# One transposed column a maximum in the first attention, with the residual, key-bias and load orders around it changed

### What is the reference?

```python
# _ln, _layernorm: normalise over the last axis (with gain and bias in _ln)
def block_a(x):                                    # 16 heads, head size 16, one key and value head
    h = _ln(x, ln1_g, ln1_b)
    q = (h @ wq + bq).reshape(B, S, 16, 16)
    k, v = split(h @ wkv + bkv)
    probs = softmax(where(causal, einsum('bshd,btd->bhst', q, k) * 16 ** -0.5, lowest))
    x1 = einsum('bhst,btd->bshd', probs, v).reshape(B, S, 256) @ wo + bo + x
    h = _ln(x1, ln2_g, ln2_b)
    return gelu(h @ wfc + bfc) @ wproj + bproj + x1        # inner size 1024
def ffn(x):                                        # weights rounded to 8-bit floats, inner size 768
    return (silu((x @ q8(gate_w)) * gate_scale) * ((x @ q8(up_w)) * up_scale)) @ q8(down_w) * down_scale
def block_b(x):                                    # one head of size 256, no mask
    q, k, v = split(x @ w_qkv.T + b_qkv)
    return (softmax(q @ k.T / 16) @ v) @ w_out.T + b_out

x = x + block_a(_layernorm(x))
x = x + ffn(_layernorm(x))
x = x + block_b(_layernorm(x))
x = x + ffn(_layernorm(x))
```

### What was edited?

- Load: the weights and tables are issued once both halves of x are in, and not after the first half.
- Maxima: two to four pairs of heads form a unit. A unit's maxima lie side by side in one 32-column group and are turned by one transpose (7 in all, where there were 16). Each pair's copy out of PSUM then multiplies the turned block by a column that is -1 in the pair's own two rows and 0 elsewhere, so ScalarE writes one 128-column tile for each pair, and VectorE writes the last two units of the second half.
- Order of the first attention: the first two score tiles stand before the last selection product; ScalarE makes the last stack and rounds two of the four quarters of `wfc` after the exponentials; the vector work around them moves too.
- First MLP: VectorE adds the residual (`first_mlp_sum`), TensorE's two identity products go, and the last projection product no longer stands behind the turn of `hn_0`.
- Second attention: `key_bias` is made before the first gated MLP; its product with the tokens is split between halves; `values_out` is cut in two parts, the second of which stands behind the turn; VectorE makes both copies of `pb_t`.

```diff
+
+UNITS = (((0, 2), (2, 2), (4, 4)), ((0, 2), (2, 2), (4, 2), (6, 2)))
...
-        m = [sb(f"m{i}", [P, STACK + 32 * PAIRS]) for i in range(HALVES)]
+        m = [sb(f"m{i}", [P, STACK + 32 * len(UNITS[i])]) for i in range(HALVES)]
+
+        of_pair = sb("of_pair", [P, 4])
+        of_head = sb("of_head", [P, 2])
...
-            sp.wait_ge(E("loaded_x0"), 16)
+            for i in range(HALVES):
+                sp.wait_ge(E(f"loaded_x{i}"), 16)
...
-            pool.wait_ge(E("y"), 1)
+
+            pool.wait_ge(E("lift"), 1)
+            pool.wait_ge(E("y"), HALVES)
             pool.wait_ge(E("loaded_rows"), 16)
             pool.tensor_tensor(base1[:, :, :], y[:, :, :], row["bo"].unsqueeze(1).broadcast_to([P, HALVES, H]),
                                ALU.add).then_inc(E("base1"), 1)
...
-            pool.tensor_tensor(xb[:, :, :], x_in[:, :, :], row["bproj"].unsqueeze(1).broadcast_to([P, HALVES, H]),
-                               ALU.add).then_inc(E("xb"), 1)
             wfc_low(3)
...
             variance_power(2, 0)
             variance_power(2, 1)
+            pool.tensor_tensor(xb[:, :, :], x_in[:, :, :], row["bproj"].unsqueeze(1).broadcast_to([P, HALVES, H]),
+                               ALU.add).then_inc(E("xb"), 1)
...
             variance_power(3, 0)
+            drop_grid("down", 1)
             variance_power(3, 1)
-            drop_grid("down", 1)
+            pool.wait_ge(E("hn_1"), 3)
             pool.wait_ge(E("bvo"), 1)
             pool.tensor_tensor(bvo[:, :], bvo[:, :], row["bout"], ALU.add).then_inc(E("bvo_bout"), 1)
...
-            def maxima(u, p0, n, i):
-                act.wait_ge(E("mt"), u + 1)
-                act.activation(qst[STACK:P, p0:p0 + n, tokens(i)], blocks(banks[5][STACK:P, 0:P * n], n), ACT.Copy,
-                               scale=-1.0).then_inc(E("m_act"), 1)
+            def maxima(i, r):
+
+                p0, n = UNITS[i][r]
+                act.wait_ge(E("mt"), len(UNITS[0]) * i + r + 1)
+                for j in range(n):
+                    ins = act.activation(qst[STACK:P, p0 + j, tokens(i)], banks[5][STACK:P, 0:P], ACT.Identity,
+                                         scale=of_pair[STACK:P, j:j + 1])
+                ins.then_inc(E("m_act"), 1)
...
@@ -352,23 +364,21 @@
             stack(0, 0)
             stack(2, 2)
             round_fc(0)
+            stack(3, 7)
+            maxima(0, 0)
             round_fc(1)
-            maxima(0, 0, 2, 0)
+            maxima(0, 1)
+            exps(0)
+            maxima(0, 2)
+            exps(1)
+            maxima(1, 0)
+            exps(2, 3)
+            maxima(1, 1)
+            exps(4, 5, 6, 7, 8, 9, 10, 11)
             round_fc(2)
-            maxima(1, 2, 2, 0)
-            exps(0)
-            maxima(2, 4, 4, 0)
-            exps(1)
-            maxima(3, 0, 2, 1)
-            exps(2, 3)
-            maxima(4, 2, 2, 1)
-            exps(4, 5, 6)
-            maxima(5, 4, 2, 1)
-            exps(7)
-            exps(8, 9, 10, 11)
+            round_fc(3)
             act.wait_ge(E("pv"), 3)
             act.activation(att_raw[1][:, 2 * P:], banks[7][:, 2 * P:], ACT.Copy).then_inc(E("raw1b"), 1)
-            round_fc(3)
             act.wait_ge(E("ts0"), 1)
             act.activation(ao[:, :, tokens(0)], blocks(banks[5][:, 0:H], KT), ACT.Copy).then_inc(E("ao0"), 1)
...
-            def keep(i):
-
-                act.wait_ge(E(f"hn_{i}"), 3)
-                act.activation(cur2[:, i, :], banks[PROJ[i]][:, 0:H], ACT.Copy).then_inc(E("cur2"), 1)
-
+            undo("up", 1)
             split(3, 0, 0)
-            keep(0)
-            undo("up", 1)
             split(3, 1, 7)
-            keep(1)
             act.wait_ge(E("mqk"), 1)
             act.activation(mqk, blocks(banks[6][:, :], KT), ACT.Copy, scale=H ** -0.5).then_inc(E("mqk_kept"), 1)
+            act.wait_ge(E("key_bias_made"), 1)
+            act.activation(key_bias[:, :], banks[1][:, 0:H], ACT.Copy, scale=H ** -0.5).then_inc(E("key_bias"), 1)
 
...
-            act.activation(key_bias[:, :], banks[0][:, H:2 * H], ACT.Copy, scale=H ** -0.5).then_inc(E("key_bias"), 1)
...
-            act.wait_ge(E("pt"), 2)
-            act.activation(pb_t[:, :, tokens(1)], blocks(banks[2][:, 0:H], KT), ACT.Copy).then_inc(E("pb_act"), 1)
             act.activation(scratch[:, :], ident[:, 0:1], ACT.Silu)
...
+            rows_of = ident[STACK:P, STACK:STACK + 8]
+            dve.tensor_reduce(of_head[STACK:P, :], rows_of.rearrange("p (j o) -> p o j", o=2), axis=AX_X, op=ALU.add)\
+                .then_inc(E("of_rows"), 1)
+            dve.tensor_reduce(of_pair[STACK:P, :], rows_of.rearrange("p (j o) -> p j o", o=2), axis=AX_X, op=ALU.add,
+                              negate=True).then_inc(E("of_rows"), 1)
...
-            for i in range(HALVES):
-                selections(i, *(((0, 2), (0, 1)), ((1,), (2,)))[i])
             dve.wait_ge(E("loaded_columns"), 16)
             dve.wait_ge(E("T_1"), 1)
             dve.tensor_scalar(in_full[:, 0, tokens(1)], banks[2][:, tile(0)], col["ln1_g"][:, 0:1], col["ln1_b"][:, 0:1],
                               ALU.mult, ALU.add).then_inc(E("in1_dve"), 1)
-            dve.wait_ge(E("rstd0"), 1)
-            for i in range(HALVES):
-                ins = dve.tensor_scalar(y[:, i, :], x_in[:, i, :], mv1[:, i, 0:1], rstd1[:, 0, i:i + 1],
-                                        ALU.subtract, ALU.mult)
-            ins.then_inc(E("y"), 1)
+            for i in range(HALVES):
+                selections(i, *(((0, 2), (0, 1)), ((1,), (2,)))[i])
+
+            def normalised_twice(i):
+                dve.wait_ge(E("rstd0"), 1)
+                dve.tensor_scalar(y[:, i, :], x_in[:, i, :], mv1[:, i, 0:1], rstd1[:, 0, i:i + 1],
+                                  ALU.subtract, ALU.mult).then_inc(E("y"), 1)
 
             dve.wait_ge(E("k_hi"), 1)
             dve.scalar_tensor_tensor(out=k_lo[:, :], in0=banks[3][0:HD, 0:S], scalar=col["bkv"][0:HD, :],
...
+            normalised_twice(0)
             query_low(0)
+            normalised_twice(1)
             query_low(1)
-            stack(1, 1)
-            stack(3, 5)
...
+            dve.wait_ge(E("selq"), 2)
+            dve.tensor_copy(qst[0:STACK, 2:4, :], blocks(banks[1][0:STACK, :], 2)).then_inc(E("qst_odd"), 1)
+
+            def of_unit(i, p, n):
+
+                r = next(r for r, (p0, k) in enumerate(UNITS[i]) if p0 <= p < p0 + k)
+                c = STACK + 32 * r + 2 * (p - UNITS[i][r][0])
+                return m[i][:, c:c + 2 * n]
...
-                    src = banks[SM[s % 3]][:, :].rearrange("p (q o t) -> p q o t", q=2, o=2)
-                    dst = head_pairs(0)[:, 2 * s:2 * s + 2, 0:2]
+                    src = banks[SM[s % 3]][:, :].rearrange("p (h t) -> p h t", h=4)
+                    dst = of_unit(0, 2 * s, 2)
                 else:
-                    src, dst = blocks(banks[SM[s % 3]][:, :], 2), head_pairs(1)[:, s - 4, 0:2]
+                    src, dst = blocks(banks[SM[s % 3]][:, :], 2), of_unit(1, s - 4, 1)
...
+            def turned_maxima(r, b):
+
+                p0, n = UNITS[1][r]
+                dve.wait_ge(E("mt"), len(UNITS[0]) + r + 1)
+                dve.tensor_tensor(qst[STACK:P, p0:p0 + n, tokens(1)],
+                                  banks[b][STACK:P, 0:P].unsqueeze(1).broadcast_to([32, n, P]),
+                                  of_pair[STACK:P, 0:n].unsqueeze(2).broadcast_to([32, n, P]),
                                   ALU.mult).then_inc(E("m_dve"), 1)
 
             dve.wait_ge(E("attention_clear"), 1)
-            maxima(0)
-            maxima(1)
+            for s in range(4):
+                maxima(s)
             dve.wait_ge(E("vp"), 1)
             dve.tensor_copy(vaug[:, :, 0:HD], blocks(banks[7][:, 0:2 * HD], HALVES)).then_inc(E("v"), 1)
-            for s in range(2, 12):
+            for s in range(4, 12):
                 maxima(s)
+            turned_maxima(2, 5)
+            turned_maxima(3, 4)
+            dve.wait_ge(E("pv"), 1)
+            dve.tensor_copy(att_raw[0][:, :], banks[7][:, :]).then_inc(E("raw0"), 1)
 
...
-            proj_out = [banks[b][:, 0:H] for b in PROJ]
-            dve.wait_ge(E("proj"), 1)
-            stats(3, 0, proj_out[0])
+            def first_mlp_sum(i):
+                dve.wait_ge(E("proj"), i + 1)
+                dve.wait_ge(E("base2"), 1)
+                dve.tensor_tensor(cur2[:, i, :], banks[PROJ[i]][:, 0:H], base2[:, i, :], ALU.add).then_inc(E("cur2"), 1)
+                dve.wait_ge(E("cur2"), i + 1)
+                stats(3, i, cur2[:, i, :])
+
+            first_mlp_sum(0)
             lifted("down", 1)
-            norm(3, 0, proj_out[0])
+            norm(3, 0, cur2[:, 0, :])
             lift_on("down", 1)
-            dve.wait_ge(E("proj"), 2)
-            stats(3, 1, proj_out[1])
-            norm(3, 1, proj_out[1])
+            first_mlp_sum(1)
+            norm(3, 1, cur2[:, 1, :])
...
+
+            def key_bias_sum(i):
+
```

(152 more changed lines are left out.)

### What does the profiler show before the change?

How to read it: one execution, slowest core, us unless ns; L and a number is a source line. 1 busy time by engine, 2 the same in 40 slices (tenths; PEclk the granted TensorE clock), 3 DMA queues, 4 the chain that set the end, 5 groups by cost and what they waited for, 6 DMA issues and landing times.

```text
span 90.6 us, 1578 instructions; the slowest of 8 cores (89.8 to 90.6 us)
## 1 busy us (share of the span) xinstructions
PE 81.9 (90%) x573; PEld 65.6 (72%) x573; DVE 61.6 (68%) x161; ACT 54.2 (60%) x114; POOL 30.1 (33%) x49
## 2 busy tenths in 40 slices
PE   5958999999999999999998899999999897699960
PEld 1313797678787768998877499998898572599940
DVE  5377459999645478999977649759425847657770
ACT  6313786799955729969989568590342580286400
POOL 5850006546697340945360800002440005000000
PEclk9999999999999999999999999999999999999999
DMA  1397987999999000057785060000000000000003
GB/s 35 93 140 152 282 243 191 272 290 322 334 330 349 28 0 0 0 140 197 185 216 138 9 164 0 0 0 0 0 0 7 0 0 0 4 0 0 0 0 116
DMA packets 6007, 9.60 MB, mean 106 GB/s; under 512 B 752, under 2 KB 4080, under 8 KB 6000
## 3 DMA queue, kind: packets, MB, share of 16 engines
q1 hardware_dynamic: 5136, 7.15, 28.1%
q0 software_dynamic: 864, 2.36, 10.6%
HBM read 6.88 MB, written 0.26 MB: 79 GB/s over the span
## 4 chain that ended last, share of the span: by engine, by line
PE 59%; DVE 26%; POOL 4%; DMA 4%; issue 3%; ACT 2%; SPq 0%; DVEq 0%
PE bank L776 28%; DMA x_in<-in_x 4%; PE bank L858 4%; PE bank L869 3%; PE bank L1086 3%; POOL rstd L234 3%; PE bank L963 2%; PE bank L850 2%; DVE hn L632 2%; PE bank L845 2%; DVE up_raw L606 2%; PE bank L843 2%; PE bank L787 2%; DVE gate_raw L606 2%; DVE bnst L626 2%
## 5 line engine op out<-in xcount | busy, mean ns | idle before, releaser
L234 POOL TENSOR_TENSOR rstd<-mv,neg_half 128x1 f32<-128x1 f32 x8 | 4.6, 576 | 24.7 <-DVE mv L628 24.7
L702 DVE SCALAR_TENSOR_TENSOR probs<-bank,columns,probs 128x256 f32<-128x256 f32 x12 | 5.8, 484 | 5.3 <-ACT probs L456 5.0
L456 ACT ACTIVATE probs<-bank,columns 128x256 f32<-128x256 f32 x12 | 5.7, 476 | 5.1 <-PE bank L776 4.8
L782 PE MATMUL bank<-zeros_b 128*128 128x512 bf16 x21 | 7.6, 487 | 1.1 <-DVE zeros_b L492 1.1
L243 POOL TENSOR_TENSOR wfc_lo<-wfc_raw,wfc_hi 128x512 fp32r<-128x512 f32 x4 | 5.1, 1276 | 8.1 <-ACT wfc_hi L339 8.1
L564 DVE TENSOR_REDUCE m<-bank 128x2 f32<-128x512 f32 (+1 forms) x12 | 7.5, 681 | 0.2
L776 PE MATMUL bank<-wproj_raw,probs 128*128 128x256 f32 x32 | 7.4, 379 | 0.0
L349 ACT ACTIVATE probs<-bank 128x512 f32<-128x512 f32 x12 | 6.7, 598 | 0.4 <-PE bank L858 0.2
L776 PEld LDWEIGHTS bank<-wproj_raw,probs 128*128 128x128 f32 x32 | 5.9, 190 | 0.7
L776 PE MATMUL bank<-in_hi,gate_8bit 128*128 128x256 f32 x24 | 5.0, 288 | 0.9 <-DVE in_hi L669 0.9
L858 PE MATMUL bank<-mid_lo,kst 128*128 128x256 f32 x24 | 5.5, 321 | 0.1
(11 more groups left out here) (225 smaller groups left out, 234.2 us busy)
## 6 DMA issues: line engine op xcount, KB each, us to landing
wfc_raw<-in_wfc SPq DMA_DIRECT2D x1, 1024.0 KB, 8.8
wproj_raw<-in_wproj SPq DMA_DIRECT2D x1, 1024.0 KB, 18.9
gate_raw<-in_gate_w SPq DMA_DIRECT2D x1, 768.0 KB, 14.2
up_raw<-in_up_w SPq DMA_DIRECT2D x1, 768.0 KB, 17.1
down_raw<-in_down_w SPq DMA_DIRECT2D x1, 768.0 KB, 20.1
gate_raw<-gate_lift POOLq DMA_DIRECT2D x2, 384.0 KB, 3.5
up_raw<-up_lift POOLq DMA_DIRECT2D x2, 384.0 KB, 4.4
down_raw<-down_lift POOLq DMA_DIRECT2D x2, 384.0 KB, 3.6
```

The lines of the kernel that those rows point to most:

```text
L234: pool.tensor_tensor(dst, src, neg_half[:, 0:dst.shape[1]], ALU.pow).then_inc(E(ok), 1)
L456: act.activation(silu[:, t, :], banks[pairs[t % 3][0]][:, 0:S], ACT.Silu, scale=col["gate_scale"][:, t:t + 1]).then_inc(E("silu"), 1)
L702: dve.scalar_tensor_tensor(out=full[:, t, :], in0=banks[pairs[t % 3][1]][:, 0:S], scalar=col["up_scale"][:, t:t + 1], in1=silu[:, t, :], o ...
L782: pe.matmul(banks[b][:, :], zeros_b[:, :], zeros_b[:, :].unsqueeze(1).broadcast_to([P, 4, P]), start=True, stop=True)
```

### How fast was the old version?

| | us |
|---|---|
| median of 3 runs | 94.27 (93.01 to 95.41) |
| the profiled execution | 92.4 |
| its span, slowest core | 90.6 (cores 89.8 to 90.6) |
| busy PE, VectorE (DVE), ScalarE (ACT), GpSimd (POOL) | 81.9, 61.6, 54.2, 30.1 |
| share of PE and of DVE in the chain that ended last | 59%, 26% |

### What did the forecast say?

Gains and losses of four stages were to nearly cancel, with ScalarE's scaled tiles delaying the first attention. The terms summed to about 0.2 us gained; with the noise of earlier runs the forecast was 93.9 us, between 92.3 and 95.2.

### What happened to the run time?

Run time went up by 4.4%.

| | before | after |
|---|---|---|
| median, us | 93.65 (93.01 to 95.41, 4 runs) | 97.54 (97.38 to 97.59, 4 runs) |
| ratio to before | 1 | 1.0436 (95% interval 1.0335 to 1.0538) |
| profiled execution, its slowest span | 92.4, 90.6 | 97.38, 95.7 |
| spans of its eight cores | 89.8 to 90.6 | 90.7 to 95.7 |
| lowest mean granted clock of a core | 1.00 | 0.964 |

The kernel became 4.4% slower. The metric is the slowest core, and the cores now differ: these are the spans and clocks of all cores of the kernel after.

What follows compares the result with a forecast made beforehand.

Steps and rivals of the forecast that it cites:

- The start: Load of x and first weights: second half of x, seen at 4.54 us, may come up to 1 us earlier; 0.4 us gained.
- the weights would bound the first products: Start: the first weights start later and then bound the first products; 0.4 us is taken as gained there.
- The first attention: First attention: fewer transposes free 1.0 us of TensorE, but ScalarE is just as full with twelve scaled tiles; 0.5 us lost.
- The tile: First attention, ScalarE: a scaled 128-column tile takes 0.45 us, some 0.37 in succession; 4.5 us for twelve.
- the delay of the last exponential: First attention: the last exponential, which ended at 26.2 us, comes about 1.2 us later behind ScalarE's scaled tiles.
- The end of the value products: First attention: the value products behind the last exponential end some 0.8 us later.
- an earlier turn of the first half: First attention: an earlier turn of the first half returns about 0.3 us of the value products' delay.
- the fewer transposes: First attention, TensorE: nine transposes fewer, at 0.11 us each in the chain, free 1.0 us.
- The first MLP: First MLP: TensorE drops two identity products (0.43 us each), VectorE takes two additions (about 0.42 us); 0 to 0.1 us lost.
- The second attention: Second attention: key-bias product leaves the chain (0.95 us), later VectorE copies delay output products by 0.6 us; 0.3 us gained.
- the key-bias product: Second attention: the key-bias product leaves the chain, 0.95 us.
- The rival that was named: First attention: scaled tiles hold back each transpose, 2 us lost, nothing won at start, 96.3 us; slower by over 2%: 0.10.

### Why was the prediction wrong?

The forecast was 93.9 us, nearly no change; the kernel went from 93.65 to 97.54 us, 4.4% slower and outside the range. The main cause is the wait for both halves of x in front of the first weights. With that one wait undone, the changed kernel took 94.97 us against 94.00 before (1.2% slower, interval 0.5 to 1.9%). Put alone into the kernel before, it took that one from 94.00 to 95.98 us by medians (four executions, 94.06 to 96.19). The forecast had this wait among the gains. Its sum was 0.2 us gained; from the 94.27 us known then that makes 94.1, and the rest of the way to 93.9 us has no term.

**The start: forecast 0.4 us gained; 2.4 to 2.9 us lost.** The step that failed is the assumption that the second half of x was late because the core's other loads stood beside it, so that holding them would bring it forward. It did not. With the loads held, the half was seen later than 4.3 us on 13 of 32 profiled cores (four executions); with them not held, on 12 of 32 (four executions, the kernel before among them). The profile before could have told: the late half was read from its slowest core, and on the seven others it was seen at 3.7 to 3.9 us with the same loads issued beside it. A late half used to delay only itself; now it delays the column table and both first weights too, one completion behind the other. The forecast said that the weights would bound the first products, and gave that no price of its own.

The Trainium skill, "DMA: Bandwidth & Descriptors", section "Anatomy of one DMA — SWDGE (gpsimd) path", puts a fixed cost of about 2.0 us on one transfer that GpSimd issues, most of it completion. The loads here are issued by SyncE, and their times are of that order or longer: on the slowest core the 18.5 KB table was issued at 4.80 us and ended a wait at 7.4 us, 2.6 us later, and the 48 KB `wkv`, issued at 5.17 us, was used at 9.10.

**The clock: not in the forecast at all.** The row of granted clock was full in every slice of the profile before, and I took that as given. That profile was of one execution (92.4 us) without a drop: in 9 of 20 later executions of the kernel before one core or two read 0.982 or less, in one of them 0.959. In the changed kernel it was 7 of 8, and the lowest core read 0.964 in five of them. On the slowest core of the changed kernel TensorE ended its fillers at 7.7 us, waited 1.35 us for `wkv`, and the granted clock read 0.50 (1.2 GHz) from 9 to 15 us: 28 products took 8.16 us, and 5.18 us on a core of the same execution that kept 2.4 GHz. Of the 5.0 us between these two cores about 2.1 are the later start (1.0 of it the late half of x itself) and 3.0 the clock. With seven more filler products in the wait, the mean clock stayed at 0.996 or more, and the loss to the kernel before fell from 3.4 to 3.9 us to 2.29 (96.29 against 94.00), though every core paid for the filler.

By the Trainium skill, "TensorE: Matmul & The Clock Gate", section "HAM oscillation — how this bites in real kernels", waits for DMA between groups of products drop the array back to its lower clock, and the work behind them starts cold. The traces agree in kind: the drops looked at here stand behind waits for `wkv` (1.35 us), for `wq` (1.01 us) and, by way of ScalarE, for `wfc` (1.64 us of TensorE). They do not show it each time: on another core of the changed kernel a wait of 1.34 us for `wkv` left the clock at 1.00. What decides between the two stays open.

**The first attention: forecast 0.5 us lost; 1.0 us lost.** The mechanism was right: ScalarE's twelve scaled tiles, not TensorE's transposes, set the pace. On a core with full clock the time from the first key product to the first statistics rose from 22.98 to 23.97 us (core 2 in both kernels). The tile was forecast too dear (1.12 us for four, against 1.5; all twelve took 3.56 us, against 4.5) and the delay of the last exponential about right: it ended 18.25 us behind the first key product before and 19.26 us after, 1.0 us later where 1.2 was forecast. The end of the value products moved by all of that, 1.0 us, where 0.8 was forecast. And the 0.3 us that an earlier turn of the first half should have returned did not come: from the end of the value products to the first statistics it is 3.05 us before and 3.07 us after. With one copy for each unit in place of the scaled tiles, and the first weights issued early, the kernel took 94.10 us (ratio 1.0018, 0.9969 to 1.0068), 0.87 us less than with the scaled tiles. That is the second cause, and what is left is not clear of zero. The gain that the fewer transposes should have brought did not show either: with one copy a unit the last exponential ended 18.24 us behind the first key product, as before.

**The first MLP: forecast 0 to 0.1 us lost; 0.1 us lost.** From the statistics behind the output projection to the first gated product it took 20.50 us before and 20.60 after. VectorE adds in 0.42 us what TensorE did in 0.43, at a place where VectorE is the later engine.

**The second attention: forecast 0.3 us gained; 0.1 us gained.** From the end of the first gated MLP to the first row maximum 0.75 us was won (8.67 to 7.92 us), where 0.95 was forecast for the key-bias product. From there to the second gated MLP 0.69 us was given back (8.06 to 8.75 us), where 0.6 was forecast, because VectorE copies the probabilities only after the second half of the value product. Both signs were right.

**The way to the slower side.** The rival that was named, a loss of 2 us in the ring of the first attention, is not what happened; that ring cost 1.0 us. The strongest rival should have been the late first weights.

### What carries over to other kernels?

A wait that holds loads back puts their completion in series with the slowest transfer ahead of them; price the first use of each held load by that chain, and hold only what is used late. With the first weights issued early and only the later loads held, the kernel had the same ratio to before (1.0125) as with none held (1.0120). Read all cores: an average or a single fast core (90.7 us here) hides what the slowest pays, and what is read from the slowest alone may not hold for the others. Even a short wait of TensorE has to be priced with the clock that may fall behind it (3.0 us on the slowest core here). And when an instruction is traded from a full engine to another, look at how full the second one is at that very stage: 16 transposes became 7, and ScalarE's writes of the maxima in the same ring went from 2.49 us (five at 0.38, one at 0.59) to 3.56 us (four groups at 0.61, one at 1.12).

### What did the runs show of the hardware that was not expected?

- The second half of x either was there by the time that VectorE used it, at 3.6 to 3.9 us, or was seen only at 4.3 to 5.0 us, on cores that changed from run to run, and just as often with no other load of the core in flight (13 of 32 cores with the loads held, 12 of 32 with them not held). On the slowest core of the changed kernel, where it was seen at 4.74 us, nearly all of x had moved by 3 us: in the windows below the last number is GB/s (229 KB in the first of these microseconds, 7 KB in the next), and both halves are 256 KB. What makes the rest late was not tried.

```profile
2.00:3.00 1.00, 1.00 (x4) 0.34 (x3) 0.52 (x4) 0.50 (x3) 0.85 (x5) 1.00 0.92 229
3.00:4.00 1.00, 1.00 (x3) 0.30 (x2) 0.76 (x3) 0.51 (x3) 0.55 (x4) 1.00 0.02 7
```

- Products can run at half speed while the record reads 1.00: on one core of the kernel with more fillers nine products with zeros of 512 columns took 3.74 us at a recorded clock of 1.00, and the key product on core 0 of the changed kernel took 1.81 us instead of 1.03. So a clock of 1.00 in these records does not show that no time was lost to it. Durations of equal products are the check on that record.
- In the changed kernel TensorE paused for 0.67 to 1.78 us on four of eight cores at a product with the identity (line 984), with nothing in the profile to wait for; no core of the kernel before did. The pause ended between 29.6 and 32.4 us. This program has one more transfer in an instruction queue (4 instead of 3):

```profile
30.16 0.59 PE L984 MATMUL bank<-base,ident 128*128 128x256 f32 x2 [1.77 <-issue]
```

  It did not fall on the slowest core of the changed kernel (core 3), so it is no part of that time. The three variants with the first weights issued early had it on 1, 6 and 4 of 8 cores, the changed kernel timed again on 4, the one with seven more fillers on none, though it has the 4 transfers too, and the kernel before with the loads held (3 transfers) on none. In the kernel with only the later loads held it fell on the slowest core (1.22 us), so it may be a part of what that one lost; no run separates it. That it is a load of instructions is a guess that no run tested. The Trainium skill, "Runtime: NRT & Kernel Launch", section "Instruction fetch mechanics", has instructions streamed in blocks by a DMA queue, mostly hidden; no run here shows whether this pause is such a refill.
